# A fused FFN, recurrence and mixture-of-experts kernel: sigmoid rounding moved to ScalarE, maxima over two PSUM banks, recurrence inputs loaded under the products, one-hot parts of 20, 20, 16 and 8

## The edit

- ScalarE writes the sigmoid times 65536 as 32-bit integers; VectorE's separate rounding goes, and its product takes the integers with a `min`. The later scales carry the factor.
- VectorE takes the maxima of the up units two banks at a time.
- 16 up units are turned into integers ahead of the second half, then 2 with each piece (before: 30, then 2 until all were done).
- The recurrence's inputs (`C`, `U`, `W`, condition, bias, first tokens) are loaded inside `stage_gate_up`, after the last up unit, into the part of the x buffers behind block 0, and TensorE multiplies `C` by the condition there. GpSimd's small work in `stage_down` goes to VectorE; the high and low parts of the first tokens are split by halves.
- The one-hot matrices are built in parts of 20, 20, 16 and 8 instead of 16 each; three of the four low parts of the first expert's weights are computed in `stage_route`, in front of the wait for the inverse product.
- The first four gathers have a semaphore each, and the first four transposes each wait for their own.

```diff
-    AHEAD, EARLY = 6, 30
+    AHEAD, EARLY, EACH = 6, 16, 2
+    SIG = 65536.0
...
+        Ri = Rf.bitcast(I32)
...
-        ps = [s.ps(f"p{i}", [P, BLK]) for i in range(FO)]
+        ps_two = [s.ps(f"p{i}", [P, 2 * BLK]) for i in range(FO // 2)]
+        ps = [ps_two[i // 2][:, i % 2 * BLK:(i % 2 + 1) * BLK] for i in range(FO)]
...
+            @block.sync
+            def _(sp):
+                sp.wait_ge(again_mm, UNITS)
+                d_gru, d_small, d_xin0 = (keep[n] for n in ("d_gru", "d_small", "d_xin0"))
+                for raw, name in (("cond_w", "C_gru"), ("U_raw", "U_gru"), ("W_raw", "W_gru")):
+                    for g in range(GATES):
+                        sp.dma_start(keep[raw][:, g], a[name][g].rearrange("(k p) n -> p k n", p=P)).then_inc(d_gru, 16)
+                sp.dma_start(keep["condT"], a["condT"].rearrange("(k p) b -> p k b", p=P)).then_inc(d_small, 16)
+                sp.dma_start(keep["bias"], a["b_gru"]).then_inc(d_small, 16)
+                sp.dma_start(keep["gwraw"], a["gate_w"].rearrange("(k p) e -> p k e", p=P)).then_inc(d_small, 16)
+                sp.dma_start(keep["xin0"], a["xT"].rearrange("(k p) n -> p k n", p=P)[:, :, 0:BLK]).then_inc(d_xin0, 16)
+                sp.wait_ge(d_gru, 16 * 3 * GATES)
+                sp.wait_ge(d_small, 48)
+                sp.wait_ge(d_xin0, 16)
...
+                pe.wait_ge(keep["d_gru"], 16 * 3 * GATES)
+                pe.wait_ge(keep["d_small"], 48)
+                for g in range(GATES):
+                    for m in range(K):
+                        for k in range(K):
+                            c0 = (g * K + m) * BATCH
+                            ins = pe.matmul(keep["ps_v"][:, c0:c0 + BATCH], keep["cond_w"][:, g, k, m * P:(m + 1) * P], keep["condT"][:, k],
+                                            start=(k == 0), stop=(k == K - 1))
+                ins.then_inc(keep["v_mm"], 1)
...
+                def fixed_point(n):
+
+                    act.wait_ge(sig_done, n + 1)
+                    cols = slice(n * PIECE, (n + 1) * PIECE)
+                    act.activation(Ri[:, cols], Rf[:, cols], ACT.Copy, scale=SIG).then_inc(sq_done, 1)
...
                     sigmoid(n)
+                    if n > 0:
+                        fixed_point(n - 1)
+                fixed_point(NP - 1)
...
-                    for u in range(EARLY + 2 * n, min(EARLY + 2 * n + 2, UNITS)):
+                    for u in range(EARLY + EACH * n, min(EARLY + EACH * (n + 1), UNITS)):
...
-                def max_of_up(u):
-                    dve.wait_ge(up_mm, u + 1)
-                    dve.tensor_reduce(upmax[:, u:u + 1], ps[u % FO][:], X, ALU.max, apply_absolute_value=True).then_inc(up_seen, 1)
-
-                def rounded(n):
-                    view = Rf[:, n * PIECE:(n + 1) * PIECE]
-                    dve.wait_ge(sig_done, n + 1)
-                    dve.tensor_scalar(view, view, 128.0, 128.0 + 65535.0 / 65536.0, ALU.add, ALU.min).then_inc(sq_done, 1)
+                def max_of_two_up(u):
+                    dve.wait_ge(up_mm, u + 2)
+                    dve.tensor_reduce(upmax[:, u // 2:u // 2 + 1], ps_two[u % FO // 2][:], X, ALU.max, apply_absolute_value=True)\
+                       .then_inc(up_seen, 2)
 
                 def product(n):
                     cols = slice(n * PIECE, (n + 1) * PIECE)
                     dve.wait_ge(sq_done, n + 1)
-                    dve.scalar_tensor_tensor(out=Rf[:, cols], in0=Rf[:, cols], scalar=-128.0, in1=uf[:, cols], op0=ALU.add,
+                    dve.scalar_tensor_tensor(out=Rf[:, cols], in0=Ri[:, cols], scalar=SIG - 1.0, in1=uf[:, cols], op0=ALU.min,
...
-                    for u in range(min(AHEAD * n, UNITS), min(AHEAD * (n + 1), UNITS)):
-                        max_of_up(u)
+                    for u in range(min(AHEAD * n, UNITS), min(AHEAD * (n + 1), UNITS), 2):
+                        max_of_two_up(u)
...
-                    rounded(n)
                     if n > 0:
                         max_of_piece(n - 1)
                     product(n)
...
-                sp.dma_start(condT[:], a["condT"].rearrange("(k p) b -> p k b", p=P)).then_inc(d_c, 16)
-                sp.dma_start(bias[:], a["b_gru"]).then_inc(d_c, 16)
-                sp.dma_start(gwraw[:], a["gate_w"].rearrange("(k p) e -> p k e", p=P)).then_inc(d_c, 16)
-                for g in range(GATES):
-                    sp.dma_start(cond_w[:, g], a["C_gru"][g].rearrange("(k p) n -> p k n", p=P)).then_inc(d_c, 16)
-                sp.dma_start(xin[:], a["xT"].rearrange("(k p) n -> p k n", p=P)[:, :, 0:BLK]).then_inc(d_x, 16)
-                sp.wait_ge(qo_done, HALVES)
-                for n, name in enumerate(("U_gru", "W_gru")):
-                    for g in range(GATES):
-                        sp.dma_start(raw[n][:, g], a[name][g].rearrange("(k p) n -> p k n", p=P)).then_inc(d_g[n], 16)
...
-                act.wait_ge(x1_done, K)
-                act.activation(x1h[:, :, 0:BLK], x1[:], ACT.Copy, scale=SC).then_inc(hi_done, 1)
+                for m in range(K):
+                    act.wait_ge(x1_done, m + 1)
+                    act.activation(x1h[:, m, 0:BLK], x1[:, m], ACT.Copy, scale=SC).then_inc(hi_done, 1)
...
-                pe.wait_ge(d_c, 48 + 16 * GATES)
-                for g in range(GATES):
-                    for m in range(K):
-                        for k in range(K):
-                            c0 = (g * K + m) * BATCH
-                            ins = pe.matmul(ps_v[:, c0:c0 + BATCH], cond_w[:, g, k, m * P:(m + 1) * P], condT[:, k],
-                                            start=(k == 0), stop=(k == K - 1))
-                ins.then_inc(v_mm, 1)
...
+                dve.tensor_scalar(bias, bias, SC, None, ALU.mult).then_inc(bias_sc, 1)
+                dve.tensor_scalar(idsc[:], cst[:, C_ID:C_ID + P], SC, None, ALU.mult).then_inc(small_hi, 1)
+                dve.tensor_scalar(gwh[:], gwraw, SC, None, ALU.mult).then_inc(small_hi, 1)
+                dve.wait_ge(small_hi, 2)
+                dve.scalar_tensor_tensor(out=gwl[:], in0=gwraw, scalar=SC, in1=gwh[:], op0=ALU.mult, op1=ALU.subtract).then_inc(small_lo, 1)
...
-    QB = 16
+    PARTS = [(0, 20), (20, 20), (40, 16), (56, 8)]
...
+                dve.wait_ge(w_hi, 2)
+                for n in range(EARLY_LOW):
+                    dve.scalar_tensor_tensor(out=quarter(keep["ewl"][0], n), in0=quarter(wst, n), scalar=SC, in1=quarter(wh[0], n),
+                                             op0=ALU.mult, op1=ALU.subtract).then_inc(low_early, 1)
                 for p in range(2):
                     dve.wait_ge(keep["d_tab"][p], 16 * (NT // 2 + 1 - p))
+                dve.wait_ge(low_early, EARLY_LOW)
...
-                    sp.wait_ge(d_g[e % 2][g], 16 * nt * (e // 2 + 1))
+                    if (e, g) != (0, 0):
+                        sp.wait_ge(d_g[e % 2][g], 16 * nt * (e // 2 + 1 - (e % 2 == 0 and g == 0)))
                     if e > 0:
                         sp.wait_ge(fc_mm, UNITS * (e - 1) + (g + 1) * HM)
                     for t in range(t0, t0 + nt):
+                        if (e, g) == (0, 0):
+                            sp.wait_ge(d_t[t], 16)
...
-                            .then_inc(d_g[p][in_group[t]], 16)
+                            .then_inc(d_t[t] if n < GROUPS[0][1] else d_g[p][in_group[t]], 16)
...
-                            act.wait_ge(d_g[p][g], 16 * nt * (i + 1))
+                            act.wait_ge(d_xt[g], 16 * nt * (e + 1))
...
-                for n in range(4):
+                dve.sem_inc(w_lo, EARLY_LOW)
+                for n in range(EARLY_LOW, 4):
```

More of the change, by code:

```diff
@@ L19 @@
 I16 = mybir.dt.int16
+I32 = mybir.dt.int32
 U16 = mybir.dt.uint16
@@ L319, in stage_gate_up @@
         unitmax = s.sb("unitmax", [P, UNITS], F32)
-        upmax = s.sb("upmax", [P, UNITS], F32)
+        upmax = s.sb("upmax", [P, UNITS // 2], F32)
         piecemax = s.sb("piecemax", [P, NP], F32)
@@ L345, in unit @@
                         for w, x in pair_products(wTh[:, w0:w0 + P], wTl[:, w0:w0 + P], x0h[:, k, cols], x0l[:, k, cols]):
-                            ins = pe.matmul(ps[bank][:], w, x, start=(n == 0), stop=(n == 3 * K - 1))
+                            ins = pe.matmul(ps[bank], w, x, start=(n == 0), stop=(n == 3 * K - 1))
                             n += 1
@@ L388, in keep_gate @@
                         act.wait_ge(gate_mm, u + 1)
-                        act.activation(R[:, o, j * BLK:(j + 1) * BLK], ps[u % FO][:], ACT.Copy).then_inc(gate_kept, 1)
+                        act.activation(R[:, o, j * BLK:(j + 1) * BLK], ps[u % FO], ACT.Copy).then_inc(gate_kept, 1)
                 def gate_integers(n):
@@ L402, in up_integers @@
                     act.wait_ge(R_done, pieces_of(u))
-                    act.activation(uf[:, u * BLK:(u + 1) * BLK], ps[u % FO][:], ACT.Copy,
+                    act.activation(uf[:, u * BLK:(u + 1) * BLK], ps[u % FO], ACT.Copy,
```

(73 more changed lines are left out.)

## What the kernel has to compute

```python
# first layer: a gated FFN, 256 -> 768 -> 256
x = act_qdq(x)
up = act_qdq(x @ lpbq_dequant(w_up).T)
gate = act_qdq(x @ lpbq_dequant(w_gate).T)
sig = fixed_qdq_u16(jax.nn.sigmoid(gate))    # clip(round(s * 65536), 0, 65535) / 65536
gate = act_qdq(gate * sig)
o = act_qdq(gate * up)
y = o @ lpbq_dequant(w_down).T               # added to x
# second layer: a recurrence of 256 steps over 16 sequences
vz, vr, vh = video @ C_z + b_z, video @ C_r + b_r, video @ C + b
z = sigmoid(x_t @ W_z + h @ U_z + vz); r = sigmoid(x_t @ W_r + h @ U_r + vr)
h = (1 - z) * h + z * tanh(x_t @ W + (r * h) @ U + vh)
# then 8 experts, the best 2 of each token, 1280 places in each expert:
# each token is given a place, gathered, multiplied by c_fc, gelu, c_proj, and added to the output
```

## Where the time went without the edit

| what | value |
|---|---|
| median of 3 runs | 1362.71 us (1361.38 to 1363.19) |
| the profiled execution: time, span | 1362.25 us, 1360.1 us |
| TensorE busy, mean granted clock | 91%, 0.942 |
| VectorE, ScalarE, GpSimd busy | 75%, 46%, 15% |
| second half of `stage_gate_up`: last maximum read at | 283.70 us |
| `stage_down`: first scaling by ScalarE (two of 1.5 us) | 285.85 us |
| recurrence: first gate activation | 318.70 us |
| routing: first one-hot, last | 896.97 us, 907.5 us |
| experts: first gather, first fc matmul | 913.65 us, 929.85 us |

### One profiled run, no edit

One profiled execution on the slowest core, in us unless ns is written; L12 is line 12 of the kernel. 1 busy time (PEld: TensorE's weight loads), 2 busy tenths in 40 slices (PEclk: granted clock), 3 DMA queues, 4 the chain that ended last, 5 costly groups with the idle time before them and its releaser, 6 DMA issues. The chain is left out here.

```text
span 1360.1 us, 46218 instructions
## 1 busy us (share of the span) xinstructions
PE 1232.5 (91%) x19397; PEld 935.7 (69%) x19397; DVE 1013.7 (75%) x4233; ACT 623.8 (46%) x1923; POOL 209.1 (15%) x174
## 2 busy tenths in 40 slices
PE   5799999238999999999999999956999999999996
PEld 3344444127889888888889888842866866867865
DVE  7667999956888888888888888874466566566562
ACT  0256936623455555454545553323444444445442
POOL 0000000000000000000000000014455355355323
PEclk9899999659999999999999999857999999999998
DMA  6000000022000000000000000239466596475412
GB/s 222 3 1 1 0 1 0 0 86 68 20 27 23 27 27 27 23 27 27 23 27 27 24 27 20 77 106 192 69 143 130 72 154 137 67 153 126 78 20 35
DMA packets 102864, 78.88 MB, mean 58 GB/s; under 512 B 53888, under 2 KB 95232, under 8 KB 102400
## 3 DMA queue, kind: packets, MB, share of 16 engines
q1 hardware_dynamic: 85456, 52.26, 14.1%
q0 software_dynamic: 15360, 21.31, 10.7%
q10 hardware_dynamic: 1840, 2.36, 0.5%
HBM read 44.97 MB, written 20.45 MB: 48 GB/s over the span
## 5 line engine op out<-in xcount | busy, mean ns | idle before, releaser
L1318 PE MATMUL ex_ps_f<-all_shared,all_ewh_fc 128*128 128x512 f16 (+1 forms) x768 | 197.8, 345 | 18.8 <-DMA all_shared<-ex_got 18.8
L346 PE MATMUL gu_ps_p<-all_x0h,all_shared 128*128 128x512 f16 x576 | 172.7, 382 | 6.9 <-DVE all_x0l L448 6.9
L1276 POOL DMA_INDIRECT ex_got<-state_rows,all_gidx x80 | 80.0, 999 | 642.0 <-POOLq L1112 618.0
L1331 PE MATMUL ex_ps_y<-all_ewl_pj,ex_Gh 128*128 128x256 f16 x640 | 174.5, 273 | 0.0
L1331 PE MATMUL ex_ps_y<-all_ewh_pj,ex_Gl 128*128 128x256 f16 x640 | 174.4, 273 | 0.0
L1331 PE MATMUL ex_ps_y<-all_ewh_pj,ex_Gh 128*128 128x256 f16 x640 | 174.4, 273 | 0.0
L1358 ACT ACTIVATE ex_gel<-ex_ps_f,all_fcb 128x512 f32<-128x512 f32 (+1 forms) x192 | 118.0, 615 | 102.3 <-PE ex_ps_f L1318 101.1
L1287 POOL DMA_INDIRECT out_dram<-ex_y,all_sidx x80 | 125.0, 1562 | 208.8 <-ACT ex_y L1369 206.7
L826 PE MATMUL gru_ps_d<-gru_qh,all_shared 128*128 128x128 f16 x672 | 148.6, 221 | 0.0
L1318 PE MATMUL ex_ps_f<-all_shared,all_ewl_fc 128*128 128x512 f16 (+1 forms) x384 | 132.4, 345 | 0.0
L1318 PEld LDWEIGHTS ex_ps_f<-all_shared,all_ewh_fc 128*128 128x128 f16 x768 | 75.3, 98 | 82.3 <-DMA all_shared<-ex_got 19.1
(11 more groups left out here) (217 smaller groups left out, 3912.9 us busy)
## 6 DMA issues: line engine op xcount, KB each, us to landing
all_wst_fc<-in_c_fc_dram SPq DMA_DIRECT2D x8, 1024.0 KB, 6.4
all_wst_pj<-in_c_proj_dram SPq DMA_DIRECT2D x8, 1024.0 KB, 11.1
state_rows<-gru_rows SPq DMA_DIRECT2D x33, 128.0 KB, 1.7
lg_xin<-in_xT_dram SPq DMA_DIRECT2D x8, 512.0 KB, 6.9
gru_xin<-in_xT_dram SPq DMA_DIRECT2D x28, 128.0 KB, 2.2
out_dram<-gru_xrows SPq DMA_DIRECT2D x28, 128.0 KB, 1.7
all_shared<-in_iota_dram SPq DMA_DIRECT2D x1, 2048.0 KB, 7.4
out_dram<-all_cst SPq DMA_DIRECT2D x20, 64.0 KB, 2.0
```

The source lines that it names most:

```text
L346: ins = pe.matmul(ps[bank][:], w, x, start=(n == 0), stop=(n == 3 * K - 1))
L1276: pool.indirect_dma_start(out=got[p][:, t], out_offset=None, in_=table, in_offset=bass.IndirectOffsetOnAxis(ap=gidx[:, n:n + 1], axis=0))\
L1318: ins = pe.matmul(ps_f[u % RFC][:, 0:nt * P], w, x, start=(n == 0), stop=(n == 3 * K - 1))
L1331: ins = pe.matmul(ps_y[t % 2][:, 0:D], x[gb][:, k, cs], w[p][1][:, k], start=(n == 0), stop=(n == 3 * HM - 1))
```

## On the chip

New time over old: 0.9856, so faster.

| | before | after |
|---|---|---|
| median, four runs each | 1362.95 us | 1343.70 us |
| lowest and highest | 1361.38, 1364.83 us | 1340.84, 1346.38 us |
| ratio, 95% interval | | 0.9856 (0.9842 to 0.9871) |
| profiled execution: time, span | 1362.25, 1360.1 us | 1340.84, 1339.0 us |

The account below looks back on a forecast made before the run. Every later stage starts only when the one before is through, so gains on that path move the end: 8 + 8 + 4.5 less 0.6 and 1 is 19 us, giving 1344 us, range 1336 to 1352 us.

Parts of the forecast that it names:

- The down term: Down product: it can start some 3 us into the stage; 8 us counted of the possible 10, more matmuls at half clock.
- The product term: Gate and up products: about nine of VectorE's sixteen roundings, 0.87 us each, leave the path, a gain of 8 us.
- the later first product: Gate and up products: the later first product may cost TensorE up to 1 us.
- Maxima of two banks: Up maxima: TensorE is busy for all 65 us there, so lighter maxima on VectorE bring nothing.
- ScalarE's extra passes: Gate and up products: sixteen more passes of about 1.5 us; ScalarE through near 202 us, ahead of VectorE's last product near 217.
- The hold-up by the loads: Loads end about with VectorE's last maximum; the product of C behind them may hold the stage up by 1 us.
- Routing and first expert: Transposes start behind the first gather, not the fourth, 4 to 5 us earlier (4.5 summed); inverse product delayed 0.6 us.
- The larger first one-hot part: Routing: the inverse product is gapless from its first part, so a larger first part delays it by 0.6 us.
- The way to a slower kernel: TensorE falls to half clock near 194 us and stays there: about 1376 us in all; chance of slower 0.03.

## Looking back

### Why the prediction held, and where two of its terms missed

The prediction was 1344 us, and 1343.7 us was measured. The gains came in the three parts where they were forecast, but that the total came so close is in part luck: two terms missed in opposite ways, by some 2.5 us each. In the two traces, which differ by 21.1 us where the medians differ by 19.3, the sum of the forecast (19 us) is 2 us short.

**The main cause.** About half of the gain is the down stage: its first matmul comes 10.6 us sooner behind the start of the stage. Before, TensorE waited 8.7 us of that stage for the weights of `C`, spent 5.3 us on them, and only then began the down product, 13.9 us behind the start of the stage. Now the loads and that product lie under the second half of the products, and it begins after 3.2 us. With only the loads and the down stage put back the kernel took 1353.5 us instead of 1343.7, and the first down matmul came 13.4 us behind the start of the stage. The other two parts are smaller: with only the product stage put back the kernel took 1348.4 us, with only one wait for the first four gathers 1346.15 us.

**The down term was undersized: 8 us forecast, 10.6 to 11.2 in the traces.** Of a possible 10 us the forecast kept 8. The step that failed is that more of the down matmuls would run at half clock and give part of the gain back. The distance from the first down matmul to the last sum was 10.3 us before and 9.8 us after. TensorE's granted clock was 0.50 at the start of the down product both times, although before it came straight from the 5.3 us of narrow products, and it rose some 4.8 us behind the first down matmul before (0.94 in the second stretch below puts it at 304.5 us) and 3.7 us after (0.62 puts it at 287.0 us). Busy time by stretch (length, busy us and count of TensorE, its weight loads, VectorE, ScalarE and GpSimd, then the granted clock, DMA share and GB/s), of the kernel before, then of the one after:

```profile
300.00:304.00 4.00, 4.00 (x11) 1.43 (x10) 2.06 (x5) 3.74 (x8) 0.00 (x0) 0.50 0.03 9
304.00:308.00 4.00, 4.00 (x19) 1.80 (x18) 2.10 (x4) 0.00 (x0) 0.00 (x0) 0.94 0.00 0
```

```profile
222.00:226.00 4.00, 1.77 (x5) 0.66 (x6) 1.92 (x2) 3.98 (x4) 0.00 (x0) 0.53 0.00 0
226.00:230.00 4.00, 4.00 (x13) 1.48 (x12) 3.68 (x3) 4.00 (x7) 0.00 (x0) 0.62 0.00 0
284.00:288.00 4.00, 4.00 (x13) 1.46 (x12) 3.58 (x7) 2.93 (x4) 0.00 (x0) 0.62 0.00 0
288.00:292.00 4.00, 4.00 (x20) 1.86 (x19) 2.04 (x4) 0.00 (x0) 0.00 (x0) 1.00 0.00 0
```

So the preceding narrow products had bought no clock that the change could lose. The 0.6 us between 10.3 and 9.8 can't be counted as a gain of the change either: in four traces with this same down stage, and TensorE's rest ahead of it at 3.5 to 4.2 us, that distance was 9.8 to 10.8 us, with the rise of the clock 3.7 to 5.7 us behind the first down matmul. The Trainium skill, page "TensorE: Matmul & The Clock Gate", section "What's actually happening", says that the clock is throttled by default and that activity releases it; this trace agrees for the wide matmuls, while the narrow products, recorded as busy for 5.3 us from 294.56 us, were all at 0.50.

**The product term was oversized: 8 us forecast, 5.5 in the traces.** The forecast was that nine of VectorE's sixteen roundings leave the path. They do, 0.87 us each, 7.8 us. The failed step is that nothing would be added on VectorE's path but up to 1 us by the later first product. Three things were added. With the rounding gone, each maximum stands right behind the product it reads: 3.45 us a piece instead of 3.33; with the product put first the second half started 1.0 us sooner. Maxima of two banks were read as neutral ("bring nothing there"); with maxima of one bank, and all else as after, the second half started 1.1 us sooner: the last maximum takes 0.69 us instead of 1.23, and TensorE waits 0.2 us for banks instead of 0.7. What is left, 0.3 us, is the end of the last up maximum with one bank against the kernel before (60.20 to 59.93 us behind the scale). There VectorE waits 4.8 us for ScalarE's third pass ahead of the first product, and TensorE 0.2 us for banks, which it did not before; that this is the 0.3 us is read from the trace, and no run took it out alone. 7.8 less 1.0, 1.1 and 0.3 is 5.4 us.

**ScalarE's extra passes.** That ScalarE would be through ahead of VectorE held, with room: its last rounding ended near 196 us, and the forecast was 202 us. What the sum took for granted is the smaller number of early units. With 30 of them, and all else as after, ScalarE was through with them at 231 us, 8 us behind the scale that it then needs, and the kernel took 1349.8 us; the second half then started 2.3 us later behind the scale of the gate than before the change (104.3 to 102.0 us). Moving the rounding to ScalarE paid only together with the sixteen units.

**The hold-up by the loads.** The forecast was that the loads and the product of `C` may hold the end of the stage up by 1 us, and the sum took off a single 1 us for this and for the later first product together. The hold-up did not come in the trace: the loads were in at 274.1 us, 4 us ahead of the end of VectorE's last maximum and not together with it, and the product of `C` ended 0.3 us ahead of VectorE's last scale, and the second half is 58.14 us long with the loads in it and without. But the margin is thin: in one of the other traces with the same product stage it ended 0.3 us behind that scale, and the second half was 0.07 us longer.

**Routing and first expert: 4.5 less 0.6 forecast, 5.2 less 0.5 measured.** The transposes behind single gathers did most of it, 3.9 us: with one wait for four gathers again the first fc matmul came 14.9 us behind the first gather instead of 11.0. The 1.3 us beyond that were not in the forecast. The second gather went from 1.64 to 0.98 us with three of VectorE's four low-part operations moved ahead of it, and the transposes start 0.7 us sooner with one wait for four as well. The Trainium skill, "GPSIMD Engine Reference", section "Key points", says that GpSimd shares its SBUF interfaces with VectorE and contends with instructions that have two inputs there; the second gather took 1.64 us beside these operations and 0.98 us without, which agrees, though no run isolated it. The first gather is no sign of it: it took 1.83 us with these operations beside it all along, and 1.81 us after the change, where the only one left ended 0.8 us into it. The larger first one-hot part delayed the inverse product by 0.6 us, as forecast: it is gapless, so only its start counts. Nothing in the traces pays this back, and no run put the equal parts back alone.

**The way to a slower kernel,** TensorE falling to half clock while ScalarE makes it wait near 194 us and staying there, did not come as forecast: TensorE waited 3.3 us there, to 196.6 us, and stayed at full clock. It came in small later. TensorE waited 6.8 us to 224.2 us; the clock was 0.53 from 222 to 226 us, 0.62 from 226 to 230 us (the stretches above), and then back at 1.00. The second half lost nothing by it, as 22 units were ahead of their use.

Not settled: what made the 0.6 us between the first transpose and the first fc matmul that stay gained with one wait for four gathers, and why four runs of the kernel after spread over 5.5 us. Of its parts, the opening stage moved by up to 1.7 us and the recurrence by 1.5 us between traces of these kernels.

### What to carry to other kernels

A long stage start can be one chain of load, small product and large product, as here: count from the start of the stage to the first instruction of the work that can't move, and move the whole chain in front of it under a stage that another engine bounds. When work goes to an engine with room, look at what that engine does next and who waits for it; here the extra passes would have cost more than they gave if the batch behind them had not been cut from 30 to 16 units. When an operation between two dependent ones is removed, the pair becomes adjacent and its wait shows, here 0.12 us a piece; swap the order so that another operation lies between.

### What the runs showed of the hardware

- On VectorE two operations of 1536 columns and 1.75 us start 1.66 us apart when the second doesn't read the first, and 1.78 us when it does and waits for it. The Trainium skill, page "VectorE: DVE Perf Modes", section "The DRAIN you can't avoid", found that semaphores between copies cost nothing extra; here the order that avoids the wait was 0.12 us faster a piece and 1.0 us over the stage, and the measurement decides.
- TensorE's narrow products (24 of 16 columns in float32, 5.3 us recorded as busy) stood behind waits of about 11 us and more in all eight traces and stayed at 1.2 GHz throughout. The down product behind them needed 9.3 to 10.8 us from first matmul to last sum, and no more of it behind a long rest: 9.3 us behind 25.8 us without work, 10.3 us with none. It went with the moment at which the clock rose: 2.7 us behind the first down matmul in the trace of 9.3 us (0.91 in the first line puts it at 292.7 us), 5.7 us in that of 10.8 us (0.85 in the second puts it at 289.2 us):

```profile
292.00:296.00 4.00, 4.00 (x18) 1.77 (x17) 3.71 (x6) 1.56 (x2) 0.00 (x0) 0.91 0.00 0
```

```profile
288.00:292.00 4.00, 4.00 (x17) 1.72 (x16) 1.39 (x3) 0.00 (x0) 0.00 (x0) 0.85 0.00 0
```
